# Gate logits from extra columns of two projections, earlier zero rows, a new order, and a join over four engines

## The edit

The gate's logits no longer come from the transposed normalised rows. The gate's weights, times the first gain, are appended as 8 columns to the weights of the self attention's value projection (for the row itself) and, multiplied through the output projection, to its weights; the mean and the inverse deviation are applied to the 8 sums afterwards. Three steps W.gate0 to W.gate2 prepare these columns. E.xT and TensorE's E.gate are gone, and the copy of the rows is a step E.copy. The zero rows are written after item 29's ranks, from one zero row that is repeated, over a longer stretch, and the sends of items 30 and 31 wait for them. FIRST, ORDER and LAST are new lists. The join is written out for all 28 tiles: VectorE does statistics and gain, GpSimd a power for two tiles at once and the final addition, ScalarE the scaling, with 8 result buffers in place of 4.

```diff
+LAST_KNOWN = NB - 3
+BEHIND = (NB - 1 - LAST_KNOWN) * T + P
...
-JOIN = Plan(JT, 8, JR, {"A": 0, "B": 1}, ["A.add", "B.norm"], {})
+RR = 8
+JOIN = Plan(JT, JT, 1, {"A": 0, "G": 1, "V": 1, "R": 3, "S": 4}, ["A.add", "G.gain", "V.power", "R.scale", "S.store"], {})
...
-        wsq, wsk, wsv, wso = (sb(n, [P, DC, D]) for n in ("wsq", "wsk", "wsv", "wso"))
+        wsq, wsk = (sb(n, [P, DC, D]) for n in ("wsq", "wsk"))
+        wsv, wso = (sb(n, [P, DC, D + E]) for n in ("wsv", "wso"))
...
-                    elif step == "E.rank" and t.p is None and t.item("E") == NB - 2:
-                        sp.wait_ge(zero_set, 1)
+                    elif step == "E.rank" and t.item("E") == LAST_KNOWN:
+                        sp.wait_ge(rows_zeroed, 5)
                         sp.wait_ge(rows_known, 1)
                         for e in range(E):
...
-                            sp.dma_start(io["sent"][bass.ds(row_no, T + P), :].rearrange("(p two) d -> p two d", two=2),
-                                         zero_rows[:, :, :]).then_inc(tails_zeroed, DMA)
+                            sp.dma_start(io["sent"][bass.ds(row_no, BEHIND), :].rearrange("(p r) (h d) -> p (r h) d", r=4, h=2),
+                                         zero_row[0:BEHIND // 4, :].unsqueeze(1).to_broadcast([BEHIND // 4, 8, SENT // 2])
+                                         ).then_inc(tails_zeroed, DMA)
...
+                if n == 3:
+                    sp.wait_ge(taken["W.gate"], 3)
...
-                        if t.p is None and t.item("E") == NB - 1:
+                        if t.item("E") > LAST_KNOWN:
                             pool.wait_ge(tails_zeroed, E * DMA)
...
+                if t.active("V") and t.item("V") % 2:
...
+                    pool.tensor_tensor(join_inv[:, k - 1:k + 1, :], join_moments[:, k - 1:k + 1, 1:2],
+                                       minus_half[:, :].unsqueeze(1).to_broadcast([P, 2, 1]), ALU.pow).then_inc(join_inverted, 1)
+                if t.active("R"):
...
+                    pool.tensor_tensor(result[:, k, :], result[:, k, :], x1_in[:, n * D:(n + 1) * D],
+                                       ALU.add).then_inc(join_summed, 1)
...
-                    elif step == "E.xT":
+                    elif step == "E.copy":
...
-                        drain(t, step, xmT[:, :, :].rearrange("p c t -> p (c t)"), bank[:, 0:DC * T])
...
+                    act.activation(result[:, k, :], join_gain[:, t.slot("R", JR), :], ACT.Copy,
+                                   scale=join_inv[:, t.slot("R", JR), :]).then_inc(join_scaled, 1)
...
+                        dve.tensor_tensor(y_gate[:, t.slot("C", 3), :], bank[0:T, D:D + E], out_gate[0:T, :], ALU.add)
...
+                        dve.tensor_tensor(row_gate[:, :], bank[0:T, D:D + E], y_gate[:, t.slot("E", 3), :], ALU.add).then_inc(row_gated, 1)
...
+                        dve.scalar_tensor_tensor(centred[:, :], minus_gain[0:T, :], moments["E"][:, 0:1], row_gate[:, :],
+                                                 ALU.mult, ALU.add).then_inc(row_centred, 1)
...
-                        dve.tensor_tensor(logits[:, :], bank[0:T, 0:E], gate_b[0:T, :], ALU.add).then_inc(taken["E.gate"], 1)
+                        dve.scalar_tensor_tensor(logits[:, :], centred[:, :], inv_std["E"][:, :], gate_shift[0:T, :],
+                                                 ALU.mult, ALU.add).then_inc(logits_made, 1)
...
-                    dve.scalar_tensor_tensor(result[:, kB, :], join_gain[:, :], join_inv[:, kB, :], x1_in[:, bass.ds(t.item("B", D), D)],
-                                             ALU.mult, ALU.add).then_inc(result_steps, 1)
...
+                    if n % 2:
+                        dve.wait_ge(join_measured, 2 * n + 2)
+                        dve.tensor_scalar(join_moments[:, k - 1:k + 1, 1:2], join_moments[:, k - 1:k + 1, 1:2], TOP * TOP * EPS, None,
+                                          ALU.add).then_inc(join_steady, 1)
...
+                    if step == "W.gate0":
+                        weights(pe, "C")
+                        for c in range(DC):
+                            for i in range(DC):
+                                mm = pe.transpose(bank[:, c * D + i * P:c * D + (i + 1) * P], wso[:, i, c * P:(c + 1) * P], ident[:, :])
...
+                    elif step == "W.gate1":
...
+                        for i, (w, moving) in enumerate(jobs):
+                            for c in range(DC):
+                                mm = pe.matmul(bank[:, i * E:(i + 1) * E], w[:, c, :], moving[:, c, :], start=c == 0 and i == 0,
+                                               stop=c == DC - 1, skip_group_check=i > 0)
...
+                    elif step == "W.gate2":
...
-                    elif step == "E.xT":
-                        pe.wait_ge(gained, t.item("E", 2, 2))
-                        transpose_cols(t, step, xm[:, k, 0, 0:D], T, DC)
-                    elif step == "E.gate":
-                        pe.wait_ge(taken["E.xT"], t.item("E", 1, 1))
-                        for c in range(DC):
-                            mm = pe.matmul(bank[0:T, 0:E], xmT[:, c, :], gate_w[:, c, :], start=c == 0, stop=c == DC - 1)
...
-                            mm = pe.matmul(bank[0:T, 0:D], yT[:, c, :], wsv[:, c, :], start=c == 0, stop=c == DC - 1)
+                            mm = pe.matmul(bank[0:T, 0:D + E], yT[:, c, :], wsv[:, c, :], start=c == 0, stop=c == DC - 1)
...
-                        pe.wait_ge(result_steps, t.item("A", 2, 1 - 2 * JR))
+                        pe.wait_ge(join_gained, t.item("A", 1, 1 - JR))
```

More of the change, by code:

```diff
@@ L174 @@
 ORDER = [
[L175 to L178, removed]
[3 rows of a table added]
+    "D.s", "A.k0+1", "E.gate", "M.mT", "B.s2", "E.norm", "E.pick", "E.rank", "D.pv"]
@@ L180 @@
 FIRST = """
[L181 to L190, removed]
@@ L191 @@
-    C.qk1 E.xT M.max2 A.v0 M.max3 C.bias A.v1 D.s E.gate M.mT A.k0 F.out B.s2 E.pick C.bias E.rank F.shift F.load
-    B.pv1 N.ln D.pv F.res""".split()
-LAST = """
[L195 to L216, removed]
@@ new lines @@
+    S.set A.k0 A.xT A.k1 A.q A.v0 N.ln S.mask A.xT N.ln N.load M.max0 A.k0 M.max1 A.v1 M.max2 F.load M.max3 A.k1 A.q
+    M.mT B.s0 A.v0 M.max0 B.s1 A.v1 B.pv0 N.ln N.load N.load M.max1 A.xT W.gate0 N.ln B.s2 F.load B.pv1 A.k0 M.max2
+    B.pv2 A.q M.max3 A.xT F.res A.k1 A.k0 F.oN M.mT A.k1 B.s0 W.fold F.aT N.load B.s1 W.gate1 M.max0 B.pv0 W.gate2
+    M.max1 A.q B.pv1 M.max2 A.v0 M.max3 A.v1 B.s2 A.v0 M.mT M.max0 N.ln F.out A.v1 B.s0 N.load B.pv2 F.norm A.v0
+    B.s1 C.yT F.oN F.load M.max1 A.k0 C.bias M.max2 F.aT A.v1 B.s2 C.qk0 F.out F.res A.xT M.max3 B.pv0 C.qk1 N.load
@@ new lines @@
+    N.ln A.k1 X.max M.mT A.q B.pv1 A.xT B.pv2 M.max0 B.s0 X.mT F.norm A.k0 M.max1 A.k1 D.s C.v F.res C.yT F.shift
+    F.oN M.max2 B.pv0 F.aT M.max3 N.ln C.qk0 B.s1 F.out A.q D.pv F.res F.load M.mT B.s2 F.norm B.pv1 C.v N.load
+    C.qk1 M.max0 B.pv2 F.shift F.load E.oN X.max F.res M.max1 C.yT A.xT F.oN B.s0 F.shift F.aT C.v X.mT B.s1 C.qk0
+    B.pv0 B.pv1 B.s2 F.out C.qk1 E.aT D.s E.out B.pv2 F.norm M.max2 A.k0 F.oN M.max3 A.q A.k1 M.mT F.load X.max C.yT
+    C.bias D.pv B.s0 E.oN E.gate A.v0 A.v1 E.pick E.norm B.s1 E.rank C.v E.aT M.max0 F.aT E.out A.k0 M.max1 C.qk0
@@ new lines @@
+    F.out M.max2 E.copy X.mT C.qk1 B.pv0 M.max3 A.v0 D.s E.send A.v1 E.gate M.mT E.norm C.bias E.pick B.s2 N.load
+    C.bias E.rank D.pv N.load""".split()
+LAST = """
+    N.ln F.load B.pv1 F.norm F.res E.copy B.pv2 B.s0 F.shift A.k1 F.oN N.load N.ln A.xT C.yT B.s1 C.v F.res A.q E.oN
+    N.ln A.xT F.shift X.max C.qk0 E.aT A.v0 M.max0 A.k0 M.max1 C.bias A.k1 M.max2 F.load X.mT C.qk1 M.max3 E.out A.q
+    D.s F.aT E.gate B.pv0 E.norm B.pv1 D.pv B.s2 A.v1 N.load E.pick M.mT F.out B.s0 F.shift E.oN E.send B.pv2 M.max0
+    A.k0 E.rank X.max A.v0 E.aT B.s1 F.norm X.mT E.out M.max1 A.xT F.oN A.k1 C.yT M.max2 F.aT M.max3 F.load E.norm
+    E.send C.qk0 E.copy N.load F.out M.mT D.s C.v C.qk1 F.load D.pv F.norm E.gate X.max A.q A.v1 B.pv0 E.oN B.s2
+    B.pv1 X.mT C.bias C.bias E.aT M.max0 E.pick B.pv2 C.yT B.s0 F.res N.ln E.out C.qk0 B.s1 F.shift E.rank A.xT
+    E.norm A.k0 B.s2 A.k1 F.oN M.max1 A.q C.v F.aT D.s C.qk1 F.out M.max2 B.pv0 F.norm D.pv M.max3 A.v0 M.max0
+    E.copy M.mT A.v1 B.pv1 X.max B.pv2 F.shift B.s0 E.gate E.oN C.yT F.res F.oN B.s1 F.res E.aT F.aT A.v0 B.pv0
+    N.load B.s2 N.ln E.out A.v1 F.out M.max1 E.send C.qk0 C.v M.max2 A.xT C.qk1 X.mT X.max E.norm B.pv1 N.load
+    F.shift A.k0 M.max3 F.norm B.pv2 E.pick A.k1 X.mT A.q M.mT N.ln D.s A.v0 E.rank C.bias B.s0 A.xT A.k0 E.gate
+    D.pv B.s1 A.v1 C.yT B.pv0 M.max0 C.v M.max1 F.load C.qk0 F.oN E.copy B.pv1 M.max2 F.aT C.qk1 M.max3 E.oN F.res
+    A.q N.ln E.send B.s2 E.aT F.out D.s M.mT B.pv2 F.norm E.out E.copy X.max E.norm A.v0 F.shift B.s0 F.load F.load
+    E.pick A.k1 F.oN D.pv C.yT E.send E.rank B.s1 E.oN A.v1 E.gate E.copy A.k0 M.max0 C.qk0 X.mT E.aT M.max1 B.pv0
```

(132 more changed lines are left out.)

76 lines of the change are left out of this document (30 added, 46 removed), and 3 rows, old and new, of the table ORDER.

## The computation

```python
x = x + tanh(g_xattn[0]) * xattn(layernorm(x), ctx, ctx)      # 16 heads of 16
y = layernorm(x)
r = y + attention(y)                                          # 16 heads of 16
m = ln(r, ln1_g, ln1_b)
gates = softmax(m @ gW + gb)                                  # 8 experts
top2_scores, top2_idx = top_k(gates, 2)
ff = sum over the two experts of score * (relu(m @ W1[e] + b1[e]) @ W2[e] + b2[e])
x = x + tanh(g_ffn[0]) * ln(m + ff, ln2_g, ln2_b)
```

## The kernel as it stood

| what | value |
|---|---|
| median of 3 runs (lowest to highest) | 1208.41 us (1208.14 to 1208.72) |
| profiled execution, its span | 1209.34 us, 1207.6 us |
| busy: TensorE / VectorE / ScalarE / GpSimd | 1137.3 / 822.5 / 702.1 / 265.9 us |
| 300 to 700 us: TensorE / VectorE / ScalarE busy | 398.76 / 286.41 / 287.61 us of 400 |
| 700 to 880 us: TensorE busy | 170.38 us of 180 |
| 880 to 908 us (attention to experts): TensorE busy, granted clock | 7.62 us of 28, 0.50 |
| first tile of the experts, first tile of the join on TensorE | 907.99 us, 1154.89 us |
| 1165 to 1208 us (join): VectorE busy, DMA share, rate | 34.36 us of 43, 0.64, 196 GB/s |
| join, VectorE, mean of one: statistics, gain, aggregate, addition, result | 424, 464, 169, 154, 485 ns |
| join, GpSimd, mean of one power | 662 ns |
| GpSimd, mean of one addition 112 x 256 (attention) | 737 ns |

### Profiler output for the unedited kernel

The page is one execution under the profiler, slowest core; times in us unless marked ns, Lnnn a source line. Parts: engine busy times, 40 slices in busy tenths (PEclk is TensorE's granted clock), DMA queues, the critical chain, the costliest instruction groups (busy, mean ns, idle before and its releaser), DMA issues. The chain is left out here.

```text
span 1207.6 us, 36699 instructions
## 1 busy us (share of the span) xinstructions
PE 1137.3 (94%) x13088; PEld 859.7 (71%) x13089; DVE 822.5 (68%) x2325; ACT 702.1 (58%) x1218; POOL 265.9 (22%) x371
## 2 busy tenths in 40 slices
PE   7999999999999999999999999999838999999964
PEld 4567677777777777777776667767628999999942
DVE  5656777767777776777776767776844666666667
ACT  4667767777777777777776766766513333333200
POOL 1011121221122112212222111212321222222233
PEclk9999999999999999999999999999958999999989
DMA  6322122211111111111121012101035222222165
GB/s 158 92 74 69 51 72 75 68 42 33 34 36 55 34 34 38 38 33 34 47 66 38 10 30 58 37 22 52 29 93 184 72 73 70 72 72 70 53 211 163
DMA packets 61141, 78.27 MB, mean 65 GB/s; under 512 B 13224, under 2 KB 46120, under 8 KB 60872
## 3 DMA queue, kind: packets, MB, share of 16 engines
q1 hardware_dynamic: 47224, 53.32, 15.8%
q0 software_dynamic: 6096, 15.66, 4.0%
q10 hardware_dynamic: 7680, 7.34, 1.9%
HBM read 51.32 MB, written 24.98 MB: 63 GB/s over the span
## 5 line engine op out<-in xcount | busy, mean ns | idle before, releaser
L763 ACT ACTIVATE probs<-quad 125x1792 f32<-125x1792 f32 (+1 forms) x128 | 213.0, 1664 | 89.6 <-PE quad L1264 89.5
L844 ACT ACTIVATE scored_half<-quad 112x750 bf16<-112x750 f32 (+1 forms) x160 | 131.4, 821 | 80.6 <-PE quad L1252 80.5
L1001 DVE TENSOR_REDUCE row_max_A<-quad 112x2 f32<-112x750 f32 x128 | 120.2, 939 | 49.4 <-PE quad L1252 49.0
L1418 PE MATMUL bank<-tile_inT,tile_w 128*128 128x128 f32 x1008 | 125.1, 278 | 0.3 <-ACT tile_w L876 0.3
L1418 PEld LDWEIGHTS bank<-tile_inT,tile_w 128*128 128x128 f32 x1008 | 119.8, 195 | 0.8 <-ACT tile_w L876 0.7
L1003 DVE TENSOR_REDUCE row_max_A<-scored_half 112x2 f32<-112x750 bf16 x128 | 118.5, 926 | 1.1 <-ACT scored_half L844 1.0
L1430 PE MATMUL quad<-output_w,hiddenT 128*128 x504 | 119.1, 380 | 0.0
L1252 PE MATMUL quad<-kT_A,qT_A 32*112 32x375 f32 x1024 | 115.1, 519 | 3.9 <-ACT qT_A L752 1.7
L1169 DVE TENSOR_SCALAR hiddenT<-bank,hidden_b 128x128 f32<-128x128 f32 x252 | 70.9, 344 | 57.7 <-PE bank L1418 57.7
L1242 PE MATMUL bank<-ctxT,wxk 128*128 128x375 f32 x256 | 97.3, 503 | 5.4 <-DMA bxk<-in_bxk_dram 5.4
L725 POOL DMA_INDIRECT kept_dram<-tile_out,take_back x63 | 60.4, 959 | 187.2 <-DVE tile_out L1192 180.6
(11 more groups left out here) (209 smaller groups left out, 2036.2 us busy)
## 6 DMA issues: line engine op xcount, KB each, us to landing
ctxT<-in_ctxT_dram SPq DMA_DIRECT2D x32, 375.0 KB, 3.3
tile_in<-sent_dram SPq DMA_DIRECT2D x63, 129.0 KB, 2.1
join_in<-kept_dram SPq DMA_DIRECT2D x28, 256.0 KB, 3.5
hidden_w<-in_hidden_w_dram SPq DMA_DIRECT2D x8, 512.0 KB, 4.7
output_w<-in_output_w_dram SPq DMA_DIRECT2D x8, 512.0 KB, 5.3
x_in<-in_x_dram SPq DMA_DIRECT2D x32, 112.0 KB, 2.9
x_res<-in_x_dram SPq DMA_DIRECT2D x32, 112.0 KB, 2.7
kept_dram<-x_shift SPq DMA_DIRECT2D x32, 112.0 KB, 2.0
```

The costliest lines, as they stand in the source:

```text
L763: act.activation(probs[0:rows, t.buffer("probs", step), :, :], quad[0:rows, :, 0:U * T], ACT.Exp, scale=SCALE).then_inc(taken[kind_of(step ...
L844: act.activation(scored_half[:, t.buffer("half", step), 0:RT // 2 * n].rearrange("t (r s) -> t r s", s=n), quad[0:T, RT // 2:RT, 0:n], ACT ...
L1001: dve.tensor_reduce(row_max["A"][:, i:P // 2:ROWS], quad[0:T, 0:RT // 2, 0:S], AX_X, ALU.max).then_inc(taken[kind], 1)
L1418: mm = pe.matmul(hidden_bank[k][:, f * P:(f + 1) * P], tile_w[:, k, c, f * P:(f + 1) * P], tile_inT[:, k, c, :], start=c == 0, stop=c == D ...
```

## Timing with the edit

Slower: a run takes 0.64% more time than it did.

The changed kernel takes 1216.45 us (1215.22 to 1220.53, 9 runs), the kernel before beside it 1209.27 us (10 runs): the ratio is 1.0064, with a 95% interval of 1.0053 to 1.0075. It is slower by 7.2 us, where 31 us less had been forecast. The two profiled spans, 1214.8 and 1207.6 us, differ by the same 7.2 us, so the traces can be compared stage by stage. A rank product (E.rank) is the last TensorE step in an item's part E, and "turn" is the distance between two of them in the loop; times are in us, and the table also holds the experiments that follow.

The account below looks back on a forecast made before the run. TensorE was taken to bound attention (busy 398.8 of 400 us) and VectorE to set the join's pace. 1208.4 - 16 (attention) - 7 (its end) - 8 (join) = 1177 us, expected between 1166 and 1190 us.

Parts of the forecast that it names:

- 7 us less at its end: End of attention: last send released sooner, about 4.7 us, and logits some 2 us sooner; counted as 7 us.
- issued one item sooner: End of attention: the last send, issued at 900.91, waits for the zero rows; issuing these one item sooner gives about 4.7 us.
- The expected gain in attention: Attention stage: 22 us off TensorE, 2 us given back to extra columns, about 3 us to gate steps; counted as 16 us.
- first step: Attention, TensorE: dropping transposes (0.29 us) and gate product (0.41 us) from every batch item saves 0.70 x 32 = 22 us.
- The strongest way to the other side: Loop: new order starves TensorE by 2.5 us in 18 turns, 45 us against 31 saved, 1222 us; chance of slower 0.04.
- The preparation of the columns: Start of kernel: three new gate steps are 22 products and transposes of two passes, about 3 us.
- The shorter way to the logits: End of attention: without transposes, copy and gate product after the norm, the logits come some 2 us sooner.
- The join: Join: VectorE sets 1.65 us an item; relieved, 1.3 to 1.4 us, first third already bound by loads; about 8 us.
- the next limit: Join: transfers come next, 393 KB an item at 196 GB/s over a busy share of 0.64, 1.28 us.

## Review

### Why the prediction was wrong

The forecast was 1177 us: 16 us less in attention, 7 us less at its end, 8 us less in the join. Measured was 7.2 us more. By stage the traces give +6.5 us up to the last rank product, +5.5 us from there to the first expert tile, -0.5 us in the experts and -4.3 us in the join (a rank product is an item's last TensorE step in the attention stage). Against the forecast that is 22.5 us too much in attention, 12.5 us at its end and 3.7 us in the join.

**The main cause of the loss is how the zero rows are written.** The prediction took them to be out of the way once they were issued one item sooner, which it put at 4.7 us. It read only when they start, and even that moved little: SyncE issues the first write at 882.8 us, and did so at 884.4 before. They are now written in 704 pieces of 516 bytes a region, where 120 pieces of 2064 bytes were written before, and issuing the eight writes takes SyncE 22.1 us in place of 13.9. The sends of the last two items wait for them, four sends in a row: the last row numbers are there at 902.5 us, the first of these sends goes at 910.3 and the last at 914.1. With the same rows in pieces of 4128 bytes, taken from another buffer, the eight writes took 13.3 us and the kernel 1207.0 us, level with before (ratio 0.9992). That edit gives about 9 us, more than the whole 7.2 us of the slowdown.

By the Trainium skill, "DMA: Bandwidth & Descriptors", section "How a descriptor splits into AXI transactions", a descriptor (one stretch of bytes to move) is split at 256 bytes and leaves a short transaction over, and with a start that is not at a multiple of 256 bytes it fetches bytes that are not used. No run here shows these transactions. What the runs show is the number of packets of all transfers in SyncE's queue between 870 and 925 us, 6761 with 516-byte pieces and 2034 with 4128-byte pieces.

**The expected gain in attention failed in its first step**, that the two steps (the transposes of the normalised rows and the gate product) taken off TensorE give back the time of their slots, 0.29 and 0.41 us an item. In the loop, where each of 18 turns does the work of one item, a turn shrank by 0.25 us, and by 0.20 us with the old order, not by 0.64. The gate product stood between two uses of the four PSUM banks that hold the attention scores. From one set of scores to the next it takes 1.1 us of products and about 1.87 us until ScalarE has emptied the banks, 2.96 us in all. Before, with the product in between, it took 3.01. So the product was all but free, and when it went, a wait for the exponentials of 0.24 us took part of its place. With half of the product left out of the kernel before, a turn shrank by 0.05 us and not by 0.2. The next interval, 3.87 us, has the product with the exponentials in its chain as well (1.1 + 1.87 + 0.9) and is the same within 0.01 us in every kernel here; moving the rank products out of it gave nothing (1207.0 us with and without the move, both with the wide zero rows). Of the transposes' 0.29 us a part was taken by the value projection ahead of them, now 264 columns wide, whose slot grew from 0.86 to 0.98 us. That TensorE was busy for 398.8 of 400 us was read as its being the only limit; a second chain, TensorE's scores and ScalarE's exponentials in turn, was 0.05 us below.

By the Trainium skill, "Perfetto Trace Analysis", section "Matmuls", independent groups of products should rotate through different PSUM banks so that emptying one overlaps the next products. The trace agrees: here all scores share one set of four banks, and the two intervals named above, 2.96 and 3.87 us between uses of that set, are the ones that stay.

**The strongest way to the other side was rightly named and wrongly placed.** The new order was said to threaten the 18 turns of the loop, by 2.5 us each. In the loop it costs nothing against the old one (26.36 and 26.42 us). It loses 6.0 us ahead of the loop and 4.9 us behind it: with the lists of before, the last rank product comes at 891.4 and not at 901.3 us. The kernel gained only 3.4 us from that, 1213.1 us, because the zero rows then were what the sends waited for. This loss is about half of the miss in attention. The changed kernel is 9.0 us later than before where the loop begins (the three new steps at the start hold TensorE for 3.4 us of it), gains 4.6 us in the 18 turns and loses 2.1 us behind them, each against the kernel before. With the lists of before and the 4128-byte pieces together it takes 1203.4 us, ratio 0.9958 to the kernel before. The new join alone in the kernel before gives 1204.4 us, so the gate's columns and the earlier zero rows gain little or nothing in time even then: the sends still wait for the zero rows, 8.1 us.

**The preparation of the columns**, the three new steps at the start, was put at 3 us and is about 3.4 us on TensorE (0.6, 2.3 and 0.5 us). That step holds in size, though it counted 22 products and transposes where the trace records 4, 20 and 4.

**The shorter way to the logits** was put at 2 us for the last item and holds: from the start of the norm's last statistics step (888.80 us before, 897.78 us after) to the rank product it takes 5.9 us before and 3.5 us after. The zero rows hid it.

**The join** was right in mechanism and too large. Its pace, put at 1.3 to 1.4 us a tile, is 1.36 us (38.1 us from the first product to the last, by 28), and the next limit is the loads, as was said. But the 8 us is what 28 tiles give from the 1.65 us of the steady part, though the prediction itself named the first third as bound by loads. Over all 28 tiles the pace of before was 1.51 us (42.4 us), and 42.4 - 38.1 is 4.3 us. With the new join alone the kernel before took 1204.4 us, 4.1 us less. In the five other traces with the new join these 28 tiles took 36.0 to 36.9 us, and the one of the changed kernel has a wait of 2.4 us for a load among them; so the traces put the gain at 4.3 to 6.4 us.

What stays open: which moves in the lists ahead of the loop and behind it lose their 11 us wasn't tried one by one. Nor is it shown what the kernel would take with zero rows that no send waits for.

### What to carry to other kernels

Before counting an engine's step as saved time, measure the interval between the two uses of the buffer that it stands between: if the chain that empties and refills the buffer is as long as the interval, the step was all but free, and a busy share of 100% doesn't show that. When transfers are moved sooner, count their pieces and what waits for their end, not only when they start. And take a stage's saving from its mean pace over all tiles, not from its steady part.

### What the runs showed that was not expected

The issue of one write of zero rows took SyncE 954 ns with 704 pieces and 326 ns with 88 pieces of the same bytes, and the mean distance from one write to the next fell from 3.0 to 1.85 us. Part of the rest is the register load ahead of each write, whose median fell from 1.50 to 0.84 us. A gain ahead of a wait that hangs on something else vanishes: 10 us won at the last rank product by the old lists left 2 us at the first expert tile, because the zero rows hang on an earlier item, whose row numbers came only 3.2 us sooner.
